# Routed experts in tiles of 128 slots, with the tokens as the stationary operand

### What is the reference?

```python
def _L1_ffn_ref(hidden_states, ...):
    ...
        topk_idx, topk_weight = _gate(hs, gate_weight, e_score_correction_bias)
        comb = jnp.zeros((T, E), hs.dtype).at[jnp.arange(T)[:, None], topk_idx].add(topk_weight)
        out = jnp.zeros_like(hs)
        for e in range(E):
            g = hs @ gate_proj[e].T
            u = hs @ up_proj[e].T
            inter = jax.nn.silu(g) * u
            out = out + comb[:, e:e + 1] * (inter @ down_proj[e].T)
        y = out.reshape(b, s, h)
        sg = hidden_states @ shared_gate_w.T
        su = hidden_states @ shared_up_w.T
        shared_out = jax.nn.silu(sg) * su @ shared_down_w.T
        return y + shared_out
    x = L0_attn_x
    ...
    x = _layernorm(x + _L1_ffn_ref(x, L1_ffn_gate_weight, L1_ffn_e_score_correction_bias, L1_ffn_gate_proj, L1_ffn_up_proj, L1_ffn_down_proj, L1_ffn_shared_gate_w, L1_ffn_shared_up_w, L1_ffn_shared_down_w), axis=-1)
```

### What was edited?

Tiles have 128 slots, and there are 112 of them in 56 steps of two. The tokens become the stationary operand of the gate and up product and the expert's weights the moving one, 352 columns for the gate and 352 for the up product. The gated product then has tokens on its partitions, so TensorE transposes it in three blocks (`flip`), behind the down product of the tile ahead, before ScalarE and VectorE split it. Loads of the gate and up weights have a row-number tile of their own (`gu_row`) and are issued first in GpSimd's turn, right behind the split of the weights that the buffer held; the row numbers of tokens, down weights and products share a tile (`own`).

The diff, cut to its core:

```diff
-SLOTS = 2 * P
+SLOTS = P
...
 # GpSimd
-                    pool.wait_ge(s["rows"].sem, s["rows"].part(i, r + 1))
-                    tokens(r)
-                    pool.wait_ge(s["gul"].sem, s["gul"].part(i, r + 1))
-                    weights(guf, "GU", r, gu_in)
-                    pool.wait_ge(s["dnl"].sem, s["dnl"].part(i, r + 1))
-                    weights(dnf, "DN", r, dn_in)
-                    pool.wait_ge(s["y"].sem, s["y"].part(i, 2 * r + 2))
-                    products(r)
+                    pool.wait_ge(s["asked_gu"].sem, s["asked_gu"].part(i, r + 2))
+                    gate_and_up(1 - r)
+                    pool.wait_ge(s["rows"].sem, s["rows"].part(i, r + 1))
+                    tokens(r)
+                    pool.wait_ge(s["dnl"].sem, s["dnl"].part(i, r + 1))
+                    down(r)
+                    pool.wait_ge(s["y"].sem, s["y"].part(i, r + 1))
+                    products(r)
...
 # ScalarE
+                    act.wait_ge(dn_in[r], 16 * i)
+                    act.wait_ge(s["dn"].sem, s["dn"].part(i, r))
+                    nc.scalar.copy(dnh[r][:].rearrange("p c n -> p (c n)"), dnf[r][:]).then_inc(s["dnh"].sem, 1)
+                    act.wait_ge(s["gate"].sem, s["gate"].part(i, r + 1))
+                    nc.scalar.activation(sil[r][:, 0:MOE_I], gate_bank[r][:, 0:MOE_I], ACT.Silu).then_inc(s["sil"].sem, 1)
+                    act.wait_ge(s["turned"].sem, s["turned"].part(i, r + 2))
+                    lead_of_tokens(q, s["xh"].sem)
+                    act.wait_ge(gu_in[r], 16 * (i + 1))
+                    act.wait_ge(s["up"].sem, s["up"].part(i, r + 1))
+                    lead_of_gate_and_up(r, s["guh"].sem)
+                    act.wait_ge(s["flipped"].sem, s["flipped"].part(i, r + 1))
+                    nc.scalar.copy(ih[r][:].rearrange("p c t -> p (c t)"), turned_bank[:, 0:3 * P]).then_inc(s["ih"].sem, 1)
+                    act.wait_ge(y_out[r], 16 * i)
+                    act.wait_ge(s["dn"].sem, s["dn"].part(i, r + 1))
+                    nc.scalar.copy(y[r][:], y_bank[r][:]).then_inc(s["y"].sem, 1)
...
 # VectorE
+                    dve.wait_ge(s["guh"].sem, s["guh"].part(i, r + 2))
+                    trail_of_gate_and_up(q, s["gul"].sem)
+                    dve.wait_ge(s["gul"].sem, s["gul"].part(i, r + 2))
+                    nc.vector.tensor_copy(gu_row[q][:], rows[:, 1, bass.ds(i * 2 + (r + 1), 1)]).then_inc(s["asked_gu"].sem, 1)
+                    dve.wait_ge(s["sil"].sem, s["sil"].part(i, r + 1))
+                    dve.wait_ge(s["up"].sem, s["up"].part(i, r + 1))
+                    nc.vector.tensor_tensor(sil[r][:, 0:MOE_I], sil[r][:, 0:MOE_I], up_bank[r][:, 0:MOE_I], ALU.mult).then_inc(s["prod"].sem, 1)
                     dve.wait_ge(s["turned"].sem, s["turned"].part(i, r + 1))
                     dve.wait_ge(dn_in[r], 16 * i)
+                    dve.wait_ge(y_out[r], 16 * i)
+                    nc.vector.tensor_copy(own[r][:], rows[:, :, bass.ds(i * 2 + r, 1)].rearrange("p k o -> p (k o)")).then_inc(s["rows"].sem, 1)
                     dve.wait_ge(s["xh"].sem, s["xh"].part(i, r + 2))
+                    trail_of_tokens(q, s["xl"].sem)
+                    dve.wait_ge(s["dnh"].sem, s["dnh"].part(i, r + 1))
+                    nc.vector.tensor_tensor(dnl[r][:].rearrange("p c n -> p (c n)"), dnf[r][:],
+                                            dnh[r][:].bitcast(F32).rearrange("p c n -> p (c n)"), ALU.subtract).then_inc(s["dnl"].sem, 1)
+                    dve.wait_ge(s["ih"].sem, s["ih"].part(i, r + 1))
+                    nc.vector.tensor_tensor(il[r][:].rearrange("p c t -> p (c t)"), turned_bank[:, 0:3 * P],
+                                            ih[r][:].bitcast(F32).rearrange("p c t -> p (c t)"), ALU.subtract).then_inc(s["il"].sem, 1)
...
 # TensorE
                     pe.wait_ge(s["gul"].sem, s["gul"].part(i, r + 1))
                     pe.wait_ge(s["xl"].sem, s["xl"].part(i, r + 1))
-                    for c, (o, m) in enumerate(ICH):
-                        pe.wait_ge(s["prod"].sem, s["prod"].part(i, 3 * r + c - 2))
-                        for u in range(2):
-                            last = exact3(pe, gu_bank[c][0:m, u * SLOTS:(u + 1) * SLOTS], lambda k: guh[r][:, u, k, o:o + m],
-                                          lambda k: gul[r][:, u, k, o:o + m], lambda k: xh[r][:, k, :], lambda k: xl[r][:, k, :])
-                        last.then_inc(s["gu"].sem, 1)
-                    pe.wait_ge(x_in[q], 32 * (i + r))
+                    pe.wait_ge(s["prod"].sem, s["prod"].part(i, r - 1))
+                    for u, (out, made) in enumerate(((gate_bank[r], "gate"), (up_bank[r], "up"))):
+                        exact3(pe, out[:, 0:MOE_I], lambda k: xh[r][:, k, :], lambda k: xl[r][:, k, :],
+                               lambda k: guh[r][:, u, k, :], lambda k: gul[r][:, u, k, :]).then_inc(s[made].sem, 1)
+                    pe.wait_ge(x_in[q], 16 * (i + r))
                     turn(q)
                     pe.wait_ge(s["dnl"].sem, s["dnl"].part(i, r))
-                    pe.wait_ge(s["il"].sem, s["il"].part(i, 3 * r))
-                    for h in range(2):
-                        ...
+                    pe.wait_ge(s["il"].sem, s["il"].part(i, r))
+                    pe.wait_ge(s["y"].sem, s["y"].part(i, r - 1))
+                    for c, (o, m) in enumerate(ICH):
+                        last = exact3(pe, y_bank[r][:], lambda k: ih[q][0:m, c, :], lambda k: il[q][0:m, c, :],
+                                      lambda k: dnh[q][0:m, c, :], lambda k: dnl[q][0:m, c, :], start=(c == 0), stop=(c == 2), n=1)
+                    last.then_inc(s["dn"].sem, 1)
+                    pe.wait_ge(s["prod"].sem, s["prod"].part(i, r + 1))
+                    for k in range(3):
+                        flip = pe.transpose(turned_bank[:, k * P:(k + 1) * P], sil[r][:, k * P:(k + 1) * P], ident[:])
+                    flip.then_inc(s["flipped"].sem, 1)
```

More of the change, by code:

```diff
@@ L2076, in rows_of_tiles, with shared_experts @@
         self.link(nc.vector.scalar_tensor_tensor(row[:], of_tile[:], float(P), row[:], ALU.mult, ALU.add))
-        self.link(nc.vector.tensor_copy(self.expert_row[:], row[:]))
-def shared_experts(nc, K, bank, a, acc, w6, slot6, x_row, y_row, expert_row, xh, xl):
+        self.link(nc.vector.tensor_copy(self.expert_row, row[:]))
+def shared_experts(nc, K, bank, a, acc, w6, slot6, rows, xh, xl):
     N, NB = B * NT, 4
@@ L2102, in shared_experts @@
     with nc.Block() as block:
-        routing = Routing(nc, ph, nc.vector, bank, w6, slot6, expert_row)
+        routing = Routing(nc, ph, nc.vector, bank, w6, slot6, rows[:, 1, 0:TILES])
         logits = routing.view(routing.c1, N * P)[0:MOE_E]
@@ L2227, in _ @@
             expert(2, {0: routing.weights, 1: routing.weights_of_tokens, 3: routing.rows_of_tiles})
-            nc.vector.memset(y_row[:, :, 0:1], NOWHERE).then_inc(rows_made, 1)
+            nc.vector.memset(rows[:, 1, TILES:], NOWHERE).then_inc(rows_made, 1)
+            nc.vector.memset(rows[:, 2, 0:3], NOWHERE).then_inc(rows_made, 1)
             dve.wait_ge(turned, 2)
-            nc.vector.tensor_copy(x_row[:], bank[0][:, 0:2 * TILES].rearrange("p (h t) -> p h t", h=2)).then_inc(rows_made, 1)
-            nc.vector.tensor_copy(y_row[:, :, 1:], bank[1][:, 0:2 * TILES].rearrange("p (h t) -> p h t", h=2)).then_inc(rows_made, 1)
-            dve.wait_ge(rows_made, 3)
+            nc.vector.tensor_copy(rows[:, 0, 0:TILES], bank[0][:, 0:TILES]).then_inc(rows_made, 1)
+            nc.vector.tensor_copy(rows[:, 2, 3:3 + TILES], bank[1][:, 0:TILES]).then_inc(rows_made, 1)
+            dve.wait_ge(rows_made, 4)
         @block.tensor
@@ L2285, in _ @@
             for k in range(2):
-                for h in range(2):
-                    last = pe.transpose(bank[k][:, h * TILES:(h + 1) * TILES], table[:, h * P:(h + 1) * P, k], ident[0:TILES, 0:TILES])
-                last.then_inc(turned, 1)
+                pe.transpose(bank[k][:, 0:TILES], table[:, :, k], ident[0:TILES, 0:TILES]).then_inc(turned, 1)
     nc.clear_and_free_semaphores([gate_in, consts, freed, lead, trail, logits_made, logits_out, logits_turned, given, listed, turned, rows_made,
@@ L2291, in shared_experts, with routed_experts @@
     ph.end()
-def routed_experts(nc, K, bank, a, x_row, y_row, expert_row):
+def routed_experts(nc, K, bank, a, rows):
     ph = Phase(nc, "routed")
@@ L2303, in routed_experts @@
     dnh, dnl = ph.sb2("dnh", [P, 3, D], F32R), ph.sb2("dnl", [P, 3, D], F32R)
[L2304 to L2307, removed]
+    x, xh, xl = ph.sb2("x", [P, D]), ph.sb2("xh", [P, KC, P], F32R), ph.sb2("xl", [P, KC, P], F32R)
+    ih, il = ph.sb2("ih", [P, 3, P], F32R), ph.sb2("il", [P, 3, P], F32R)
+    sil = ph.sb2("sil", [P, 3 * P])
+    y = ph.sb2("y", [P, D])
     zero, ident = ph.sb("zero", [P, DN]), ph.sb("ident", [P, P])
[L2309 to L2313, removed]
+    own, gu_row = ph.sb2("own", [P, 3], U32), ph.sb2("gu_row", [P, 1], U32)
```

(116 more changed lines are left out.)

16 lines of the change are left out of this document (removed).

### What did one profiled run look like?

One profiled execution on the slowest core, in us unless ns is written; L12 is line 12 of the kernel. 1 busy time (PEld: TensorE's weight loads), 2 busy tenths in 40 slices (PEclk: granted clock), 3 DMA queues, 4 the chain that ended last, 5 costly groups with the idle time before them and its releaser, 6 DMA issues. The chain is left out here.

```text
span 2542.2 us, 58151 instructions
## 1 busy us (share of the span) xinstructions
PE 2186.5 (86%) x22703; PEld 1860.7 (73%) x22703; DVE 1574.1 (62%) x4451; ACT 1116.7 (44%) x2296; POOL 918.6 (36%) x806
## 2 busy tenths in 40 slices
PE   7999992899997999946789949999999999999920
PEld 6777772677775888834467739999998899898920
DVE  4545544465656999979566426665565565665658
ACT  4334332466662333335411115565555555555523
POOL 0000000122222111135103766666665666666621
PEclk9999995899998999979999979999999999999965
DMA  3101103254557666444300022424346433424147
GB/s 111 40 28 40 40 32 115 94 203 184 204 196 215 156 147 182 102 138 166 131 13 1 1 76 73 139 76 140 116 150 218 146 93 123 141 75 136 40 191 282
DMA packets 183724, 302.21 MB, mean 119 GB/s; under 512 B 66554, under 2 KB 126330, under 8 KB 172894
## 3 DMA queue, kind: packets, MB, share of 16 engines
q1 hardware_dynamic: 135837, 181.83, 21.9%
q0 software_dynamic: 44992, 116.08, 13.7%
q10 hardware_dynamic: 2704, 1.67, 0.2%
HBM read 298.56 MB, written 106.27 MB: 159 GB/s over the span
## 5 line engine op out<-in xcount | busy, mean ns | idle before, releaser
L92 PE MATMUL bank<-routed_xh,routed_guh 128*128 128x256 f32 (+1 forms) x1536 | 439.1, 286 | 29.2 <-DVE routed_xl L2411 29.2
L93 PE MATMUL bank<-routed_xh,routed_gul 128*128 128x256 f32 (+1 forms) x1536 | 438.7, 286 | 0.0
L94 PE MATMUL bank<-routed_xl,routed_guh 128*128 128x256 f32 (+1 forms) x1536 | 436.8, 284 | 0.0
L2445 DVE TENSOR_TENSOR routed_gul<-routed_guf,routed_guh 128x2816 fp32r<-128x2816 f32 x64 | 197.9, 3093 | 249.1 <-ACT routed_guh L2388 249.1
L92 PEld LDWEIGHTS bank<-routed_xh,routed_guh 128*128 128x128 f32 (+1 forms) x1536 | 282.3, 184 | 37.0 <-issue 34.6
L2329 POOL DMA_INDIRECT routed_x<-mid_x,routed_xi x132 | 280.6, 2126 | 55.5 <-issue 53.1
L94 PEld LDWEIGHTS bank<-routed_xl,routed_guh 128*128 128x128 f32 (+1 forms) x1536 | 283.5, 185 | 0.0
L93 PEld LDWEIGHTS bank<-routed_xh,routed_gul 128*128 128x128 f32 (+1 forms) x1536 | 281.9, 184 | 2.1
L2338 POOL DMA_INDIRECT mid_y<-routed_y,routed_yi x132 | 138.1, 1047 | 246.9 <-ACT routed_y L2404 224.4
L2398 ACT CAST routed_ih<-routed_sil 128x256 fp32r<-128x256 f32 (+1 forms) x192 | 77.9, 406 | 235.1 <-DVE routed_sil L2450 235.1
L2388 ACT CAST routed_guh<-routed_guf 128x2816 fp32r<-128x2816 f32 x64 | 163.4, 2554 | 32.1 <-DMA routed_guf<-in_GU,routed_wi 27.6
(11 more groups left out here) (488 smaller groups left out, 5820.8 us busy)
## 6 DMA issues: line engine op xcount, KB each, us to landing
last_y<-mid_y SPq DMA_DIRECT2D x16, 1536.0 KB, 9.9
ttt_KQ<-mid_ks SPq DMA_DIRECT2D x14, 1024.0 KB, 8.4
ttt_KQ<-mid_qs SPq DMA_DIRECT2D x14, 1024.0 KB, 10.2
mid_ks<-ahead_turned SPq DMA_DIRECT2D x8, 1024.0 KB
mid_qs<-ahead_turned SPq DMA_DIRECT2D x8, 1024.0 KB
mid_ks<-ffn_kT SPq DMA_DIRECT2D x8, 1024.0 KB
mid_qs<-ffn_qT SPq DMA_DIRECT2D x8, 1024.0 KB
gla_xT<-in_xT SPq DMA_DIRECT2D x16, 256.0 KB, 3.2
```

The source lines that it names most:

```text
L92: pe.matmul(out, hi(c), whi(c), start=start and c == 0, stop=False, skip_group_check=True)
L93: pe.matmul(out, lo(c), whi(c), start=False, stop=False, skip_group_check=True)
L94: last = pe.matmul(out, hi(c), wlo(c), start=False, stop=stop and c == n - 1, skip_group_check=True)
L2445: nc.vector.tensor_tensor(gul[q][:].rearrange("p a c n -> p (a c n)"), guf[q][:], guh[q][:].bitcast(F32).rearrange("p a c n -> p (a c n)") ...
```

### How long did it take before?

| what | value |
|---|---|
| time, median of 3 runs | 2547.78 us (2538.26 to 2549.74) |
| profiled execution's own time | 2544.03 us |
| its span in the trace | 2542.2 us |
| busy shares of the span: PE, DVE, ACT, POOL | 86%, 62%, 44%, 36% |
| loop of the routed experts, first to last matmul | 1,527.5 to 2,431.6 us, 904 us |
| time from 1,512 to 2,436 us: PE, DVE, ACT, POOL busy | 887, 550, 518, 579 us of 924 |
| granted TensorE clock in that stretch | 0.97 of full speed |

### What was predicted before the run?

GpSimd's four indirect DMAs a tile were taken as the limit: 7.8 us a tile, 874 us, plus 45 for fresh weights, 919 us, 15 over today, less about 4 for the tail: 2558 us, range 2445 to 2630.

### Faster or slower?

Slower: a run takes 4.2% more time than it did.

| what | before | after |
|---|---|---|
| time, median | 2545.06 us (10 runs, 2534.0 to 2550.34) | 2651.41 us (9 runs, 2643.38 to 2660.18) |
| ratio, 95% interval | | 1.0419 (1.0398 to 1.0440): slower |
| profiled execution's own time, span | 2544.03, 2542.2 us | 2650.90, 2649.1 us |
| loop of the routed experts, first to last matmul | 1,527.5 to 2,431.6: 904 us | 1,524.0 to 2,542.3: 1,018 us |
| the loop by tiles | 64 of 14.1 us | 112 of 9.1 us |

The loop is 114 us longer; the rest of the kernel gives about 8 us back (2651.41 - 2545.06 = 106). So all of the loss lies in the loop.

What follows compares the result with a forecast made beforehand.

Steps and rivals of the forecast that it cites:

- TensorE needs 6.7 us a tile, 127 us less in all: Routed loop: 13,952 columns a tile take TensorE an estimated 6.7 us; 112 tiles about 750 us, 127 us less.
- VectorE needs 6.8 us a tile: Routed loop: weight splits 3.09 + 1.76 us, tokens' 0.69, gated product and its split 0.55 each, two small copies.
- A DMA that starts in a split gets on only when the split ends: GpSimd, routed loop: held DMAs end 0.85 us after VectorE's weight split; three pass in 6.8 us, four are needed.
- The fourth DMA wants about 1 us more, 7.8 us a tile: GpSimd, routed loop: a fourth indirect DMA adds about 1 us to 6.8 us: 7.8 us a tile, 874 us.
- Fresh weights add 45 us: Routed loop: gate and up load goes out ahead of the tokens in the same queue, with less slack: 45 us.
- the loop forecast (919): Routed loop's predicted time: 874 us of tiles plus 45 us for fresh weights, 15 us over today.
- The shorter tail gives 4 us: Kernel's tail: predicted to be about 4 us shorter, taken off the loop's 15 us over today.
- The strongest way to the other side: GpSimd's four DMAs slip between splits, 6.8 to 7.1 us a tile, near 2460 us; faster by over 0.5%: 0.40.
- The load issued ahead of the gather as a source of lateness: GpSimd's queue: gate and up load ahead of the tokens, with less slack behind it; part of the 45 us.

### Why was the prediction wrong?

The main cause, outright: each tile of 128 slots gives GpSimd four indirect DMAs, and one that starts while VectorE splits weights, with both operands in SBUF, is held until the split ends. Four do not fit into the 6.9 us that VectorE needs for a tile, the lag grows, and about every third tile waits for its tokens (33 of the 112 took over 12 us). With the splits' second operand moved to PSUM, the splits as long as before, the hold was gone and the kernel took 2462.78 us instead of 2651.41; with one DMA less per tile and the holds kept, 2479.72 us. The kernel before took 2541.75 us beside these two, and 2545.06 beside the one with the change.

Point by point:

- **TensorE needs 6.7 us a tile, 127 us less in all: the 6.7 us were right, the 127 us were never seen by themselves.** With the hold gone, the shortest tiles came 6.7 us apart. The loop took 828 us instead of 904, 76 us less; the difference to 127 went to VectorE's need and to fresh weights.
- **VectorE needs 6.8 us a tile: right.** The two weight splits took 3.08 and 1.75 us, the tokens' 0.69, product and its split 0.52 and 0.56, the copies 0.15 and 0.17: 6.92 us, with some overlap at the ends. The two small copies were put too low in the sum, by 0.15 us together.
- **A DMA that starts in a split gets on only when the split ends, so three fit a tile where four are needed: right.** Held ones ended 0.83 to 0.91 us behind the split. With three a tile and the holds kept, tiles took 7.5 us; with four, 9.1. The page "SBUF — State Buffer" of the Trainium skill (Who interferes with whom) says that a VectorE instruction with two SBUF inputs contends with a GpSimd instruction that reads SBUF, and one with at most one SBUF input outside the two-port modes does not. The trace agrees, if an indirect DMA counts as such an instruction: with one operand in PSUM the gathers' mean fell from 1951 to 972 ns.
- **The fourth DMA wants about 1 us more, 7.8 us a tile: wrong, and this is the step that failed.** The price was taken as GpSimd's own time for one more DMA, and waiting beyond it was put at nothing. As GpSimd's own time 7.8 us was nearly right: its 447 DMAs in the loop took 759 us, which with 0.30 us ahead of each makes 8.0 us a tile. But a tile took 9.1 us, and for the 1.1 us between them GpSimd itself stood idle, mostly waiting for the split of the down weights (81.3 us in all) and for the copy of the products (45.3 us). What is paid is the lateness of the DMA that happens to be held, seen from the engine that needs its data, and then by GpSimd in its turn. In the tile that waits, VectorE stood 4.10 us for the tokens (hold, then 2.40 us until they were there) and 2.02 us more for the turned product, against 0.46 and 0.17 in the next two tiles, because TensorE, after 4.02 us without work, was granted a clock of 0.51, its lower level of 1.2 GHz. GpSimd then waited 2.21 us for the split of the down weights that had become late. That tile took 12.95 us and its neighbours 7.32 and 6.91: 9.06 on average, not 7.8. Over 112 tiles the gap is 141 us.
- **Fresh weights add 45 us, since the tokens stand behind their load in the queue: the size was about right, the place not.** With the hold gone, the loop took 828 us, some 55 us over 112 tiles of 6.9. Sixteen tiles took over 8 us there (there are 16 experts), and TensorE waited 45.6 us for gathers; that this is the load ahead of them is read from the timeline, and no run took it away alone. In the kernel after they hardly add: 112 times 9.06 is 1,015 us of the loop's 1,018, which would mean that they fall into waits that are there anyway. So 141 us too little, less the 45 us, plus those 3 make the 99 us between the loop forecast (919) and that measured (1,018).
- **The shorter tail gives 4 us: right.** From the loop's last matmul to the end of the span it was 110.6 us before and is 106.8 now. The loop also began 3.5 us sooner, which makes up most of the 8 us.
- **The strongest way to the other side, GpSimd's DMAs slipping between the splits, near 2460 us: it did not happen, but its price was right.** Taking the hold away, which is what such slipping would come to, gave 2462.78 us.
- **The load issued ahead of the gather as a source of lateness: only half the matter.** With the gather put first again the kernel took 2628.39 us, some 20 us less; the load was then the one held, 3.84 us in one tile looked at, and GpSimd's own turn came to 8.5 us a tile without a pause.

How much of the 9.06 us the lower clock makes by itself was read from VectorE's waits (1.6 to 1.9 us longer in every third tile, an estimated 0.5 to 0.6 us a tile), not tested: no run held the clock up through the wait. That the loss does not begin with it shows in the run with the gather first, where 17 us at a clock of 1.00 still had tiles of 8.5 us; and with the hold gone the clock was 0.98 again in a stretch, 1,600 to 1,700 us, in which it had been 0.86.

### What carries over to other kernels?

When a tile is made smaller, count again what is paid per tile on every engine, and on GpSimd count its DMAs with the stretches in which VectorE holds them: here a tile of 14 us hid six DMAs, some of them held, and one of 7 us could not hide four. When a queue in program order falls short of its period, do not price the shortfall at the missing instruction: follow the DMA that will be held to the engine that waits for its data, landing time and a lower clock included. A split or subtraction whose second operand can be read from PSUM leaves GpSimd free, at the same length (3077 ns against 3083 here); how to bring the leading parts themselves into PSUM, and at what cost, no run here shows.

### What did the runs show of the hardware?

- Only the start of an indirect DMA is held. A load that began at 1,755.12 us, 0.36 us ahead of the 1.75 us split of the down weights, took 1.02 us as if alone; a gather that began at 1,756.45, within it, took 1.62 and ended 0.84 us behind it. In the whole loop 107 DMAs were under way when a split began, and none of them took more than 1.02 us.
- A load that moves nothing still costs GpSimd 1.0 us (3.84 when held), and its consumer waits for it as for a full one: in the run with the gather first ScalarE waited 1.54 us for such a load, until 1.14 us after GpSimd was done with it. That it was empty is read from the 62 GB/s of those 17 us: two tiles' tokens and products (four times 0.26 MB) make up all of it.
- TensorE's clock was granted at 0.51 from 1,744 to 1,750 us, after 4.02 us without work, and at 1.00 from 1,753 to 1,757. The page "TensorE: Matmul & The Clock Gate" of the Trainium skill (What's actually happening) has it that an idle engine falls to 1.2 GHz; the trace agrees, with 512-column matmuls 0.42 us apart there and 0.23 us later.
